# Storing the split terms of q and k in DRAM in the order of the score stacks

**Profiler page.** The page is one execution under the profiler, slowest core; times in us unless marked ns, Lnnn a source line. Parts: engine busy times, 40 slices in busy tenths (PEclk is TensorE's granted clock), DMA queues, the critical chain, the costliest instruction groups (busy, mean ns, idle before and its releaser), DMA issues.

```text
span 1459.1 us, 41555 instructions
## 1 busy us (share of the span) xinstructions
PE 1280.9 (88%) x14235; PEld 866.0 (59%) x14235; DVE 945.1 (65%) x1973; ACT 895.0 (61%) x1677; POOL 800.3 (55%) x1860
## 2 busy tenths in 40 slices
PE   3679889888898998899898998998998899999976
PEld 1235666656665666666666666666666566666654
DVE  3446667766776777667666766676676677667621
ACT  1145667666666676666666766666666666666651
POOL 2244656565655565656556655555565565656331
PEclk9798999999988999999999999999999899999985
DMA  2122122222221222222222222221222222222100
GB/s 52 44 61 48 49 65 61 51 54 58 64 52 45 63 62 52 50 61 60 50 51 63 59 48 53 63 52 46 62 62 47 52 64 56 50 57 60 32 6 6
DMA packets 143107, 76.23 MB, mean 52 GB/s; under 512 B 91444, under 2 KB 142901, under 8 KB 143066
## 3 DMA queue, kind: packets, MB, share of 16 engines
q1 hardware_dynamic: 143066, 75.70, 21.9%
HBM read 51.60 MB, written 24.06 MB: 52 GB/s over the span
## 4 chain that ended last, share of the span: by engine, by line
DMA 37%; SPq 23%; PE 20%; issue 8%; POOL 7%; DVE 3%; ACT 1%; POOLq 0%; ACTq 0%; DVEq 0%
DMA zd<-z_parts 18%; DMA shift_parts<-sh_rows 12%; SPq L296 12%; SPq L299 7%; DMA q_stack<-shift_parts 6%; PE exp_bank L392 5%; POOL z_parts L1059 4%; POOL z_parts L1056 3%; PE max_bank L377 3%; SPq L327 3%; PE m L455 2%; DVE z_rest L896 2%; PE m L454 2%; PE o_bank L406 1%; SPq L286 1%
## 5 line engine op out<-in xcount | busy, mean ns | idle before, releaser
L870 DVE TENSOR_REDUCE neg_max<-max_bank 125x4 f32<-125x1000 f32 x512 | 614.0, 1199 | 364.5 <-PE max_bank L377 359.9
L679 ACT ACTIVATE probs<-exp_bank 125x1000 f32<-125x1000 f32 x512 | 514.4, 1005 | 166.8 <-PE exp_bank L392 153.8
L392 PE MATMUL exp_bank<-q_stack,k_stack 51*125 51x250 bf16 (+1 forms) x2048 | 225.8, 300 | 117.7 <-DMA q_stack<-shift_parts 116.3
L406 PE MATMUL o_bank<-probs,v_aug 125*32 125x250 f32 x4096 | 291.5, 405 | 0.0
L377 PE MATMUL max_bank<-k_stack,q_stack 48*125 48x250 bf16 x2048 | 212.4, 287 | 8.1 <-DMA k_stack<-zd 6.5
L392 PEld LDWEIGHTS exp_bank<-q_stack,k_stack 51*125 51x125 bf16 (+1 forms) x2048 | 111.3, 140 | 168.3 <-DMA q_stack<-shift_parts 84.7
L1021 POOL TENSOR_TENSOR st<-st,minus_half 125x2 f32<-125x2 f32 (+1 forms) x192 | 175.0, 911 | 15.0
L406 PEld LDWEIGHTS o_bank<-probs,v_aug 125*32 125x32 f32 x4096 | 112.3, 115 | 93.4 <-issue 49.1
L1018 POOL TENSOR_TENSOR st<-st,eps_sum 125x2 f32<-125x2 f32 (+1 forms) x192 | 38.0, 198 | 203.7 <-DVE st L863 203.7
L377 PEld LDWEIGHTS max_bank<-k_stack,q_stack 48*125 48x125 bf16 x2048 | 125.1, 142 | 26.9 <-DVE neg_max L870 8.1
L690 ACT ACTIVATE hidden<-m 128x500 f32<-128x500 f32 x128 | 75.2, 588 | 80.1 <-PE m L428 80.1
(11 more groups left out here) (138 smaller groups left out, 2126.2 us busy)
## 6 DMA issues: line engine op xcount, KB each, us to landing
zd<-z_parts SPq DMA_DIRECT2D x128, 140.6 KB, 4.1
x_in<-x SPq DMA_DIRECT2D x64, 187.5 KB
k_stack<-zd SPq DMA_DIRECT2D x128, 93.8 KB
k_stack<-zd SPq DMA_DIRECT2D x128, 62.5 KB
q_stack<-zd SPq DMA_DIRECT2D x128, 46.9 KB
q_stack<-shift_parts SPq DMA_DIRECT2D x256, 5.9 KB
q_stack<-zd SPq DMA_DIRECT2D x128, 31.2 KB
k_stack<-zd SPq DMA_DIRECT2D x128, 31.2 KB
```

Source lines behind the costliest of these rows:

```text
L392: last = pe.matmul(exp_bank[0:P, par, kt * NT:(kt + 1) * NT], k_stack[k][at:at + rows, side, pair, kt * P:(kt + 1) * P], q_stack[k][at:at ...
L406: last = pe.matmul(o_bank[32 * j:32 * j + 32, side * NT:(side + 1) * NT], v_aug[k][:, side * R + kt, head, :], probs[:, head, kt, :], star ...
L679: act.activation(probs[:, head:head + 2].rearrange("p h k q -> p h (k q)"), exp_bank[0:P, :, 0:R * NT], ACT.Exp, scale=SCALE).then_inc(exp ...
L870: dve.tensor_reduce(neg_max[:, side].rearrange("p r (m g) -> p m r g", g=PAIRS)[:, :, :, pair], max_bank[0:P, :, 0:R * NT].rearrange("p m ...
```

**Starting point.**

- time, median of 3 runs: 1458.26 us (1454.63 to 1459.94)
- the profiled execution's own time: 1460.93 us
- its span: 1459.1 us
- TensorE busy: 1280.9 us (88%)
- VectorE busy: 945.1 us (65%)
- ScalarE busy: 895.0 us (61%)
- GpSimd busy: 800.3 us (55%)
- DMA packets: 143107, of which 91444 under 512 B
- share of 16 DMA engines' span: 21.9%
- chain that ended last: DMA 37%, SyncE queue 23%, TensorE 20%, issue 8%, GpSimd 7%

**Reference program.**

```python
x_origin, x_emap, x_lbp = jnp.split(x, 3, axis=1)      # 250 rows each
q = x1 @ Wq.T + bq                                      # x1, x2: layer-normed
k = x2 @ Wk.T + bk
v = x2 @ Wv.T + bv
dots = jnp.einsum('bhid,bhjd->bhij', q, k) * scale      # 8 heads of 8 columns
attn = jax.nn.softmax(dots, axis=-1)
out = jnp.einsum('bhij,bhjd->bhid', attn, v)
...
return out_oe + out_ol                                  # sides (origin, emap), (origin, lbp)
```

**Patch.** Rows of q and k are made in another order, (column, row parity) in place of (row parity, column), by the weights' layout. With it a row of `zd` for one term is the contiguous data that a stack row needs. DRAM now holds each term as often as the stacks hold it: 6 terms of 128 rows for q and for k of each side. Each term is stored behind the instruction that makes it: three stores of the high term (one for q, one for k of each side, each term written three times), three of the mid term (written twice) and two of the low term (written once). Four loads (q and k, for each parity) then bring whole stacks, all of them ahead of the store of side 0's shift. The store of y now stands ahead of the load of x. The shift's rows are ordered in the same way.

```diff
-        zd = nc.dram_tensor("zd", (1 + SIDES, 3, D, NT), BF16, kind="Internal").ap()
-        shift_parts = nc.dram_tensor("shift_parts", (SIDES, 2, 3, PAIRS, NT), BF16, kind="Internal").ap()
+        zd = nc.dram_tensor("zd", (1 + SIDES, 6, 2 * D, P), BF16, kind="Internal").ap()
+        shift_parts = nc.dram_tensor("shift_parts", (SIDES, SHROWS, P), BF16, kind="Internal").ap()
...
-        PARTS_DMAS, STACK_DMAS, SHIFT_LOADS = R, 12, 2
+        STACK_DMAS, SHIFT_LOADS, HIGH_DMAS, MID_DMAS, LOW_DMAS = 4, 2, 3, 3, 2
...
-            q_terms = zd[0].rearrange("a (i m g) c -> m a i (g c)", m=2, g=PAIRS)
-            k_terms = zd[1:1 + SIDES].rearrange("s a (i m g) c -> m (a i) s (g c)", m=2, g=PAIRS)
-            TERMS = ((0, 24, 0), (24, 16, 1), (40, 8, 2))
+            q_terms = zd[0].rearrange("t (i m g r) c -> m (t i) (g r c)", m=2, g=PAIRS, r=R)
+            k_terms = zd[1:].rearrange("s t (i m g r) c -> m (t i) s (g r c)", m=2, g=PAIRS, r=R)
...
+            def store_part(part, q_at, k_at, stored):
+                for i in range(1 + SIDES):
+                    to = zd[i, k_at if i else q_at].rearrange("t p c -> p t c")
+                    sp.dma_start(to, z_parts[:, i, part, :].unsqueeze(1).to_broadcast(list(to.shape))).then_inc(stored, 16)
...
                 if on("C"):
                     shift_store(1, c)
+                if on("A"):
+                    wait(sp, z_high, a + 1)
+                    store_part(0, slice(0, 3), slice(2, 5), high_stored)
+                if on("C"):
                     shift_load(1, c, (k - 3) % BUFS)
                 if on("A"):
+                    wait(sp, z_mid, a + 1)
+                    store_part(1, slice(3, 6, 2), slice(1, 6, 4), mid_stored)
                     wait(sp, z_low, a + 1)
-                    for r in range(R):
-                        sp.dma_start(zd[:, :, :, r * P:(r + 1) * P].rearrange("s a d c -> d (s a) c"),
-                                     z_parts[D * r:D * r + D].rearrange("p s a c -> p (s a) c")).then_inc(parts_stored, 16)
+                    sp.dma_start(zd[0, 4], z_parts[:, 0, 2, :]).then_inc(low_stored, 16)
+                    sp.dma_start(zd[1:, 0].rearrange("s p c -> p s c"), z_parts[:, 1:, 2, :]).then_inc(low_stored, 16)
...
                 if on("A"):
-                    wait(sp, parts_stored, a * (16 * PARTS_DMAS) + 16 * PARTS_DMAS)
-                    for term in range(2):
-                        load_terms(term, (k - 1) % BUFS)
+                    wait(sp, high_stored, a * (16 * HIGH_DMAS) + 16 * HIGH_DMAS)
+                    wait(sp, mid_stored, a * (16 * MID_DMAS) + 16 * MID_DMAS)
+                    wait(sp, low_stored, a * (16 * LOW_DMAS) + 16 * LOW_DMAS)
+                    ka = (k - 1) % BUFS
+                    for par in range(2):
+                        rows = slice(64 * par, 64 * par + SHIFT)
+                        sp.dma_start(q_stack[ka][rows].rearrange("p g c -> p (g c)"), q_terms[par]).then_inc(stacks_loaded, 16)
+                        sp.dma_start(k_stack[ka][rows].rearrange("p s g c -> p s (g c)"), k_terms[par]).then_inc(stacks_loaded, 16)
                 if on("B"):
                     shift_store(0, b)
-                if on("A"):
-                    load_terms(2, (k - 1) % BUFS)
-                if on("B"):
                     shift_load(0, b, (k - 2) % BUFS)
```

More of the change, by code:

```diff
@@ L85, in audio_tower_kernel @@
         fold = sb("fold", [D + 1, 2, 2, D])
-        qkv_w = sb("qkv_w", [R * D, 3, R, D])
+        qk_w = sb("qk_w", [R * D, 2, D, R])
+        v_w = sb("v_w", [R * D, R, D])
         v2_w = sb("v2_w", [R * D, R, V2])
@@ L130, in audio_tower_kernel @@
         neg_max = sb("neg_max", [P, SIDES, R, HEADS])
-        sh_parts = sb("sh_parts", [P, SIDES, R, 2, 3, PAIRS], BF16)
+        sh_parts = sb("sh_parts", [P, SIDES, 2, 3, PAIRS, R], BF16)
         sh_rest = sb("sh_rest", [P, SIDES, R, HEADS])
@@ L184, in audio_tower_kernel @@
         x_loaded = sem("x_loaded")
-        parts_stored = sem("parts_stored")
+        high_stored, mid_stored, low_stored = sem("high_stored"), sem("mid_stored"), sem("low_stored")
         stacks_loaded = sem("stacks_loaded")
@@ L228, in audio_tower_kernel @@
         N_FIRST_DMAS, N_CONST_DMAS = 8, 8 + BUFS * 2
-        N_FIRST_SET, N_LATER, N_W_TAKEN = 10, 8 + 2 * BUFS, 9
-        PARTS_DMAS, STACK_DMAS, SHIFT_LOADS = R, 12, 2
+        N_FIRST_SET, N_LATER, N_W_TAKEN = 11, 8 + 2 * BUFS, 11
+        STACK_DMAS, SHIFT_LOADS, HIGH_DMAS, MID_DMAS, LOW_DMAS = 4, 2, 3, 3, 2
         def wait(eng, semaphore, value):
@@ L270, in _ @@
             ys = out.rearrange("n (p r) d -> n p r d", r=R)
-            q_terms = zd[0].rearrange("a (i m g) c -> m a i (g c)", m=2, g=PAIRS)
-            k_terms = zd[1:1 + SIDES].rearrange("s a (i m g) c -> m (a i) s (g c)", m=2, g=PAIRS)
-            TERMS = ((0, 24, 0), (24, 16, 1), (40, 8, 2))
+            q_terms = zd[0].rearrange("t (i m g r) c -> m (t i) (g r c)", m=2, g=PAIRS, r=R)
+            k_terms = zd[1:].rearrange("s t (i m g r) c -> m (t i) s (g r c)", m=2, g=PAIRS, r=R)
             def shift_store(side, batch):
                 wait(sp, shT_taken[side], batch + 1)
-                sp.dma_start(shift_parts[side].rearrange("m a g (r c) -> r (m a g) c", r=R),
-                             sh_rows[:, side, :]).then_inc(shift_stored[side], 16)
+                sp.dma_start(shift_parts[side], sh_rows[:, side, :]).then_inc(shift_stored[side], 16)
             def shift_load(side, batch, k):
                 wait(sp, shift_stored[side], batch * 16 + 16)
+                rows = shift_parts[side].rearrange("(m a g r) c -> m a (g r c)", m=2, a=3, r=R)
                 for par in range(2):
-                    row = 64 * par + SHIFT + 3 * side
-                    sp.dma_start(q_stack[k][row:row + 3], shift_parts[side, par]).then_inc(shift_loaded[side], 16)
+                    at = 64 * par + SHIFT + 3 * side
+                    sp.dma_start(q_stack[k][at:at + 3].rearrange("p g c -> p (g c)"), rows[par]).then_inc(shift_loaded[side], 16)
+            def store_part(part, q_at, k_at, stored):
+                for i in range(1 + SIDES):
+                    to = zd[i, k_at if i else q_at].rearrange("t p c -> p t c")
+                    sp.dma_start(to, z_parts[:, i, part, :].unsqueeze(1).to_broadcast(list(to.shape))).then_inc(stored, 16)
             def load_x(n):
@@ L290, in load_x @@
                              xs[n] if isinstance(n, int) else xs[bass.ds(n, 1)].squeeze(0)).then_inc(x_loaded, 16)
[L292 to L300, removed]
             load_x(0)
@@ L322, in iteration @@
                     shift_store(1, c)
+                if on("A"):
+                    wait(sp, z_high, a + 1)
+                    store_part(0, slice(0, 3), slice(2, 5), high_stored)
+                if on("C"):
                     shift_load(1, c, (k - 3) % BUFS)
                 if on("A"):
+                    wait(sp, z_mid, a + 1)
+                    store_part(1, slice(3, 6, 2), slice(1, 6, 4), mid_stored)
                     wait(sp, z_low, a + 1)
-                    for r in range(R):
-                        sp.dma_start(zd[:, :, :, r * P:(r + 1) * P].rearrange("s a d c -> d (s a) c"),
-                                     z_parts[D * r:D * r + D].rearrange("p s a c -> p (s a) c")).then_inc(parts_stored, 16)
+                    sp.dma_start(zd[0, 4], z_parts[:, 0, 2, :]).then_inc(low_stored, 16)
+                    sp.dma_start(zd[1:, 0].rearrange("s p c -> p s c"), z_parts[:, 1:, 2, :]).then_inc(low_stored, 16)
+                if on("G"):
+                    wait(sp, y_ready, g + 1)
+                    sp.dma_start(ys[g] if isinstance(g, int) else ys[bass.ds(g, 1)].squeeze(0), y_sb[:]).then_inc(y_stored, 16)
                 if on("N") and has_next(n):
@@ L331, in iteration @@
                     load_x(n + 1)
-                if on("G"):
-                    wait(sp, y_ready, g + 1)
-                    sp.dma_start(ys[g] if isinstance(g, int) else ys[bass.ds(g, 1)].squeeze(0), y_sb[:]).then_inc(y_stored, 16)
                 if on("A"):
-                    wait(sp, parts_stored, a * (16 * PARTS_DMAS) + 16 * PARTS_DMAS)
-                    for term in range(2):
-                        load_terms(term, (k - 1) % BUFS)
+                    wait(sp, high_stored, a * (16 * HIGH_DMAS) + 16 * HIGH_DMAS)
[6 more added lines that the diff above has]
+                        sp.dma_start(k_stack[ka][rows].rearrange("p s g c -> p s (g c)"), k_terms[par]).then_inc(stacks_loaded, 16)
                 if on("B"):
                     shift_store(0, b)
-                if on("A"):
-                    load_terms(2, (k - 1) % BUFS)
-                if on("B"):
                     shift_load(0, b, (k - 2) % BUFS)
@@ L415, in shift_turn @@
             def shift_turn(side, dst):
-                pe.matmul(dst[0:SHROWS, 0:P], sh_parts[:, side].rearrange("p r m a g -> p (r m a g)"), id16[0:P, 0:P],
```

(22 more changed lines are left out.)

**Predicted.** A loop through memory was taken to bound the kernel; -2.4 + 1.1 - 1.2 = -2.5 us exceeds the 1.9 us stall, so 1458 - 116 = 1342 us, 8 times in 10 between 1300 and 1420.

**After the run.** Faster: a run takes 9.1% less time than it did.

The changed kernel takes 1328.8 us (median of 10 runs, 1325.63 to 1335.76), beside 1460.16 us for the kernel before in 10 runs. The ratio is 0.9091, with a 95% interval of 0.9056 to 0.9127. The span of the profiled execution fell from 1459.1 to 1328.8 us, by 130.3 us.

The account below looks back on a forecast made before the run.

Parts of the forecast that it names:

- Four loads in place of eight, 2.4 us off the loop: Queue ahead of side 0's shift store: eight loads taking 4.82 us become four taking 2.4 us, so 2.4 us less.
- The mid stores hold up the low ones by 1.1 us: Store queue: three mid stores at 0.66 us each, starting 0.9 us ahead of the low part, delay low stores some 1.1 us.
- The last stores land 1.2 us sooner: End of the term stores: the last two carry only 384 rows, so they land about 1.2 us sooner than 4.65.
- the way to a slower kernel that the prediction named: DMA engines fill with small rows; last stores land 2.3 us later, 1.0 us more per iteration, about 1520 us; slower: 0.10.
- The stall goes almost wholly: TensorE's wait at the first exponent scores: 2.5 us saved exceeds the 1.9 us stall, so it goes almost wholly.
- TensorE's own work then sets the period: Once the stall is gone, TensorE's own work sets the period: 1458 - 116 = 1342 us.
- The prediction's 116 us: TensorE's whole wait for the shift, 60 waits of 1.9 us each, taken off 1458 us.

**Why the prediction had the time and missed the cause.**

The prediction said 1342 us, and the kernel took 1328.8. Its frame holds: a loop through memory made TensorE wait 116.3 us, and the part between the first stack load and TensorE's next scores got shorter by 2.4 us (9.59 to 7.15). What stands behind that number is not what it said.

- **Main cause.** The q loads of the kernel before repeat eight rows of DRAM three times or twice within one transfer. With that alone taken away (plain rows of the same bytes, some of them other terms than the scores need, still twelve loads and two late stores) the kernel before fell from 1512.88 to 1345.28 us, 0.890 of its time. With the store of the shift in one block of 48 rows, in place of two of 24, as well, it fell to 1323.44 us, 0.872. The whole change gave 0.909 and 1328.8 us, on a chip on which the kernel before took 1460.16. So the form of these transfers is enough for a gain of the size of the whole one. Whether it gives more than the whole change is not shown, as the changed kernel was not run on that chip, and the changed kernel with the old forms put back was not run. The change brought the new forms about because DRAM now holds every row that a stack needs.
- **Four loads in place of eight, 2.4 us off the loop: wrong step.** The 0.76 us of a q load was taken as the price of a transfer, and the gain as the price times the number left out. It was the price of the repeated form. The changed kernel with twelve plain loads in the old order ran at 0.919, and its loop from first stack load to TensorE's scores was 7.1 us, the same as with four. Fewer loads leave the queue earlier (1.75 us in place of 3.37), but the shift store behind these larger loads then lands later (3.57 us in place of 1.92). That the loop got shorter by just the forecast 2.4 us was luck.
- **The mid stores hold up the low ones by 1.1 us: too high.** The three were taken at 0.66 us each and took 1.41 us together; in one iteration of the changed kernel the first low store was issued at 617.91, 0.45 us after GpSimd had made the low term (616.59 + 0.87).
- **The last stores land 1.2 us sooner: wrong step.** They landed 5.17 us after their issue, where it had been 4.65. From TensorE's first scores to the first stack load the changed kernel takes 11.9 to 12.2 us, where the one before takes 11.2 at full clock. The doubled rows ate up what the early issue gained: with half the rows (the others kept an old batch's values) and the same eight stores this part took 9.6 us and the kernel 0.863 of the time before, and with all stores issued behind the low term it took 15.7 us and more and the kernel 1.106. That was the way to a slower kernel that the prediction named, last stores that land 2.3 us later behind the traffic of small rows. It was there, but they landed only 0.5 us later.
- **The stall goes almost wholly: wrong in size.** TensorE's wait for the shift fell from 116.3 to 45.9 us. Of what is left, 18.2 us are a new wait of side 1, whose shift load stands in the queue behind the stores of the high term. The prediction did not look for it.
- **TensorE's own work then sets the period: wrong, and a term was missing.** The loop through memory still sets it. The shorter stall gave 70.4 us. TensorE's busy time fell by another 63.3 us (1280.9 to 1217.6), because without the long stall the granted clock stayed at 1.00 in place of 0.95. The two make 133.7 us, beside 130.3 us of span. The prediction's 116 us came close by luck: the stall's rest, 45.9 us that it took as gone, and the clock, 63.3 us that it left out, nearly cancelled. They are not two separate gains: with the stall filled by matmuls the clock rose to 1.00 and the kernel before ran at 0.977, about 34 us. That the rest of the faster matmuls becomes time only because the loop is shorter as well is inferred.

Not tried alone: the store of y ahead of the load of x. In the stretches read, neither stands on the chain between the stores and the stack loads.

**What to carry to other kernels.**

Before counting transfers, look at how each is cut: an outermost dimension of 2 or 3 on either side, such as a repetition in DRAM or a split into two blocks, can cost more than having three times as many transfers; here it did. When a loop through memory sets the period, cut it at one event and measure both halves in every variant; a change that shortens one half and lengthens the other shows only there. And when a stall shrinks, expect TensorE's clock to change with it, but price that by a run that fills the stall, not by the difference in busy time.

**What the runs showed of the hardware.**

**The packet counts fit a rule by which a transfer's outermost dimension sets on how many DMA engines it runs.** The count of packets on the hardware queue (packets, MB, share of 16 engines) is, in this order, that of the kernel before, of plain q loads, of the shift in one block, and of both:

```profile
q1 hardware_dynamic: 143066, 75.70, 21.9%
```

```profile
q1 hardware_dynamic: 146010, 75.71, 24.8%
```

```profile
q1 hardware_dynamic: 144858, 75.71, 22.2%
```

```profile
q1 hardware_dynamic: 147802, 75.72, 25.4%
```

With the same data, plain q loads made 2,944 packets more, 46 for each of 64 batches; the shift in one block made 1,792 more, 14 for each of 128 stores; both made 4,736 more, the sum. The Trainium skill's page "DMA: Bandwidth & Descriptors", in the section "Why a DMA increments its semaphore by 16 and not by 1", says that a transfer uses the largest number of engines, up to 16, that divides the slowest dimension (leaving out those of size 1) of both sides, and that each engine used adds a last write to the semaphore. By that rule the old q loads (3 x 8, 2 x 8 and 8 rows) use 3, 2 and 8 engines and the plain ones (24, 16 and 8 rows) 12, 16 and 8: 23 more for each parity, 46 for a batch. The shift store goes from 2 engines to 16, 14 more. The trace agrees to the packet. The same page's advice on using all 16 engines (section "Rules for kernel authors") warns of just this leading repetition. That the smaller number of engines is what makes the old forms slow is likely, but no view here shows the work of each engine.

**The issue time on the queue depends on the form too.** Ahead of the shift store, the issue of a q load took 0.63 to 0.76 us where plain loads of the same bytes took 0.29 to 0.42 us, and the shift store took 0.65 us in two blocks and 0.41 us in one.

**A stall of two microseconds can bring the clock down.** The kernel before, in windows around one stall (the granted clock is the third number from the end):

```profile
715.00:717.00 2.00, 0.03 (x2) 0.04 (x2) 0.00 (x0) 0.10 (x1) 1.02 (x4) 1.00 0.06 17
717.00:719.00 2.00, 2.00 (x16) 1.32 (x18) 1.34 (x2) 1.40 (x2) 0.00 (x0) 0.83 0.00 0
719.00:721.00 2.00, 2.00 (x20) 1.16 (x24) 1.33 (x3) 1.30 (x3) 1.30 (x3) 0.50 0.03 6
721.00:723.00 2.00, 1.81 (x21) 0.86 (x14) 0.99 (x3) 1.08 (x3) 1.19 (x2) 0.82 0.03 6
```

Three successive iterations of the kernel before:

```profile
716.90:738.40 21.50, 19.60 (x221) 13.17 (x221) 14.63 (x30) 13.95 (x26) 12.53 (x29) 0.92 0.23 54
738.40:760.30 21.90, 21.27 (x221) 14.29 (x221) 14.64 (x30) 14.08 (x26) 11.81 (x28) 0.84 0.23 53
760.30:780.90 20.60, 18.14 (x221) 12.66 (x221) 14.55 (x30) 13.81 (x26) 13.18 (x31) 1.00 0.24 57
```

TensorE stands still, and then runs for some microseconds at the lower of its two levels, 1.2 GHz in place of 2.4. It does so after some stalls and not after others: the stall that ends at 716.97 lasted 2.17 us and the clock fell, and one of 2.21 us that ends at 319.78 left it at 1.00. So the same 221 matmuls are busy for 18.1 to 21.3 us, but the iteration, which the loop through memory sets, varies only from 20.6 to 21.9 us. The Trainium skill's page "TensorE: Matmul & The Clock Gate" (section "HAM oscillation — how this bites in real kernels") describes a loop in which each wait for a DMA lowers the clock again. This trace agrees in part: the clock falls from 1.00 to 0.50 behind one wait, but not behind each.
